# A post-norm decoder layer on one core: x kept on chip, a new order around the transfers, weights prepared inside the first pair

### What is the reference?

```python
def attn(x):                                   # 16 heads, D = 16
    q, k, v = (split(x @ W.T + b) for W, b in ((Wq, bq), (Wk, bk), (Wv, bv)))
    attn = softmax(where(causal, einsum('bhsd,bhtd->bhst', q, k) / sqrt(D), -inf))
    return merge(einsum('bhst,bhtd->bhsd', attn, v)) @ Wp.T + bp
def xattn(query, value):                       # causal mask over (256, 77)
    return einsum('bqv,bvd->bqd', softmax(query @ value.T - 1e9 * masked), value)
def ffn(x):
    scale = maximum(mean(abs(weight)), 1e-5)
    return einsum('bsi,oi->bso', x, clip(round(weight / scale), -1, 1) * scale)
x = layernorm(x + attn(x))
x = layernorm(x + xattn(x, ctx_1024))
x = layernorm(x + ffn(x))
```

### Which lines change?

- x is loaded once per pair, into one of three buffers; the biases are added to it in place after its transposes, and the residual sum reads it there. The load of xres is gone.
- Nearly all slots have new values (those that move the transfers and the matmuls around them are shown), and the loop over pairs is written out.
- The weights wq and wk land under a semaphore of their own; the five weights are transposed and split between the projections of the first pair.
- In the last pair each layer norm's statistics are taken by batch of 256 tokens, not by pair.

```diff
-        xt = sb("xt", [P, KT, E])
+        xt = sb("xt", [P, XBUF, KT, E])
...
-        xres = sb("xres", [P, KT, E])
...
-            with eng.Fori(3, NP - 2) as p:
+            for p in range(3, NP - 2):
...
-        MT_SLOT = {21.75: 0, 27.5: 1, 33.5: 2, 39: 3}
...
-        MROW_SLOT = {19.75: 0, 26.75: 1, 32: 2, 43: 3}
-        AV_SLOT = {7.5: (0, 0), 7.75: (0, 1), 12: (1, 0), 13: (1, 1), 16.5: (2, 0), 19.75: (2, 1),
-                   23.25: (3, 0), 24: (3, 1)}
...
-        STACK_SLOT = {5.5: (0, 0), 8.25: (0, 1), 9.75: (1, 1), 11: (1, 0), 19.5: (2, 0), 22: (2, 1),
-                      23.25: (3, 0), 27.25: (3, 1)}
-        X_SLOT = {2.5: 0}
-        RES_SLOT = {2.25: 0}
...
-        XT_SLOT = {1.5: 0, 3.5: 1}
...
-        QK_SLOT = {5: (0, 0), 6.5: (0, 1), 11.25: (1, 0), 14.25: (1, 1)}
...
-        QK_LOW_SLOT = {5.75: (0, 0), 7.75: (0, 1), 17.5: (1, 0), 20.75: (1, 1)}
-        V_SLOT = {23: 0, 24.25: 1}
...
-        PROJ_SLOT = {8: 0, 10.25: 1}
...
-        SCORE_SLOT = {17.5: 0}
...
-        PT_SLOT = {20.75: 0}
...
-        FFN_SLOT = {28.25: 0, 29.25: 1}
...
-        STORE_SLOT = {36.25: 0, 44.75: 1}
+        MT_SLOT = {21.25: 0, 27.5: 1, 33: 2, 40: 3}
...
+        MROW_SLOT = {20.25: 0, 28.75: 1, 29.75: 2, 33.75: 3}
+        AV_SLOT = {4.25: (0, 0), 7: (0, 1), 13: (1, 0), 13.75: (1, 1), 17.25: (2, 0), 17.75: (2, 1),
+                   22.25: (3, 0), 24.5: (3, 1)}
...
+        STACK_SLOT = {6: (0, 0), 7.5: (0, 1), 7.75: (1, 1), 14.5: (1, 0), 19.75: (2, 1), 23: (2, 0),
+                      26.75: (3, 0), 28.75: (3, 1)}
+        X_SLOT = {7.5: 0}
+        RES_SLOT = {1.5: 0}
...
+        XT_SLOT = {1.75: 0, 4: 1}
...
+        QK_SLOT = {6.5: (0, 0), 9: (0, 1), 11.75: (1, 0), 13: (1, 1)}
...
+        QK_LOW_SLOT = {8: (0, 0), 9.5: (0, 1), 11.75: (1, 0), 17.75: (1, 1)}
+        V_SLOT = {21.25: 0, 23.5: 1}
...
+        PROJ_SLOT = {8: 0, 9.5: 1}
...
+        SCORE_SLOT = {17: 0}
...
+        PT_SLOT = {18: 0}
...
+        FFN_SLOT = {29.75: 0, 30.5: 1}
...
+        STORE_SLOT = {40: 0, 46.5: 1}
...
-            sp.dma_start(xt[:, :, :], x_tiles[:, 0:KT, :]).then_inc(x_in.sem, 16)
-            for i, w in enumerate((wq, wk, wv, wp, wf)):
-                sp.dma_start(w_raw[:, i], w.rearrange("(c p) e -> p c e", p=P)).then_inc(w_in.sem, 16)
+            sp.dma_start(xt[:, 0, :, :], x_tiles[:, 0:KT, :]).then_inc(x_in[0].sem, 16)
+            for i, w in enumerate((wq, wk)):
+                sp.dma_start(w_raw[:, i], w.rearrange("(c p) e -> p c e", p=P)).then_inc(wqk_in.sem, 16)
             with nc.allow_non_contiguous_dma(reason="biases by partition"):
                 for i, b in enumerate((bq, bk)):
-                    sp.dma_start(bqk[:, i, :], b.rearrange("(c p) -> p c", p=P)).then_inc(w_in.sem, 16)
+                    sp.dma_start(bqk[:, i, :], b.rearrange("(c p) -> p c", p=P)).then_inc(wqk_in.sem, 16)
+                for i, w in enumerate((wv, wp, wf)):
+                    sp.dma_start(w_raw[:, 2 + i], w.rearrange("(c p) e -> p c e", p=P)).then_inc(w_in.sem, 16)
...
                     if t in X_SLOT and load:
-                        need_apart(sp, mm_xT, p + 1, 2)
-                        sp.dma_start(xt[:, :, :], x_tiles[:, bass.ds((p + 2) * KT, KT), :])\
-                            .then_inc(x_in.sem, 16)
+                        need_apart(sp, z_ok[0], p + 2 - XBUF, 2)
+                        sp.dma_start(xt[:, (p + 2) % XBUF, :, :], x_tiles[:, bass.ds((p + 2) * KT, KT), :])\
+                            .then_inc(x_in[(p + 2) % XBUF].sem, 16)
                     for pair, a in tails_at(p, t, tail, late):
                         if a in RES_SLOT:
-                            need_apart(sp, z_ok[0], pair - 1, 2)
-                            sp.dma_start(xres[:, :, :], x_tiles[:, bass.ds(pair * KT, KT), :])\
-                                .then_inc(xres_in.sem, 16)
                             need_apart(sp, mm_xav, pair - 1, 2)
...
-                            need(pool, xres_in, pair, 1)
+                            need(pool, mm_xT, pair, 2)
                             if isinstance(pair, int) and pair == 0:
                                 pool.wait_ge(prep_lo, 5)
-                            pool.tensor_tensor(out=xres[:, :, :], in0=xres[:, :, :],
-                                               in1=bias_bc[:, :].unsqueeze(1).to_broadcast([P, KT, E]),
+                            xb = xt[:, pair % XBUF, :, :]
+                            pool.tensor_tensor(out=xb, in0=xb, in1=bias_bc[:, :].unsqueeze(1).to_broadcast([P, KT, E]),
                                                op=ALU.add).then_inc(xres_ok.sem, 1)
                         if a in POW_SLOT:
                             ln = POW_SLOT[a]
-                            need(pool, var_ok[ln], pair, 1)
-                            pool.tensor_tensor(out=rstd[:, ln], in0=vareps[:, ln], in1=neg_half[:, :],
-                                               op=ALU.pow).then_inc(rstd_ok[ln].sem, 1)
-                            need(pool, rstd_ok[ln], pair, 1)
-                            pool.tensor_tensor(out=shift[:, ln], in0=negmean[:, ln], in1=rstd[:, ln],
-                                               op=ALU.mult).then_inc(shift_ok[ln].sem, 1)
+                            n = PB if pair == NP - 1 else 1
+                            for b in range(n):
+                                tiles = slice(KT // n * b, KT // n * (b + 1))
+                                need(pool, var_ok[ln], pair, b + 1)
+                                pool.tensor_tensor(out=rstd[:, ln, tiles], in0=vareps[:, ln, tiles],
+                                                   in1=neg_half[:, tiles], op=ALU.pow).then_inc(rstd_ok[ln].sem, 1)
+                                need(pool, rstd_ok[ln], pair, b + 1)
+                                pool.tensor_tensor(out=shift[:, ln, tiles], in0=negmean[:, ln, tiles],
+                                                   in1=rstd[:, ln, tiles], op=ALU.mult).then_inc(shift_ok[ln].sem, 1)
...
-            for i in range(5):
-                act.wait_ge(prep_mm, i + 2)
+            def weight_high(i):
+                act.wait_ge(prep_mm, i + 1 + (i >= 2))
                 dst = wfT if i == 4 else wT_hi[i]
-                act.activation(dst[:, :, :].rearrange("p c e -> p (c e)"), ps_tail[0][:, :] if i % 2 else ps_head[:, :],
+                act.activation(dst[:, :, :].rearrange("p c e -> p (c e)"), ps_tail[i % 2][:, :],
                                ACT.Copy).then_inc(prep_hi, 1)
 
             def normalize(pair, ln, b):
                 z = ln_tiles[ln]
-                need(act, shift_ok[ln], pair, 1)
+                need(act, shift_ok[ln], pair, b + 1 if pair == NP - 1 else 1)
...
+                    if pair == 0 and (c, i) != (0, 0):
+                        weight_high(2 * c + i + 1)
...
+                    if pair == 0:
+                        weight_high(c)
...
+            def weight_low(i):
                 dve.wait_ge(prep_hi, i + 1)
-                dve.tensor_tensor(out=wT_lo[i][:, :, :].rearrange("p c e -> p (c e)"),
-                                  in0=ps_tail[0][:, :] if i % 2 else ps_head[:, :],
+                dve.tensor_tensor(out=wT_lo[i][:, :, :].rearrange("p c e -> p (c e)"), in0=ps_tail[i % 2][:, :],
                                   in1=wT_hi[i][:, :, :].rearrange("p c e -> p (c e)").bitcast(F32),
                                   op=ALU.subtract).then_inc(prep_lo, 1)
-            dve.wait_ge(prep_mm, 7)
-            dve.tensor_copy(bias_bc[:, :], ps_av[:, 0:E]).then_inc(prep_lo, 1)
+
+            def ternary_weights():
+                dve.wait_ge(w_in.sem, W_IN)
+                step(dve.tensor_reduce(wf_abs[:, :], w_raw[:, 4], axis=AX.XY, op=ALU.add,
+                                       apply_absolute_value=True))
+                dve.wait_ge(prep_mm, 3)
+                step(dve.tensor_scalar(fscale[:, :], ps_av[:, 0:1], 1.0 / (E * E), EPS, ALU.mult, ALU.max))
+                for i, half in enumerate((0.5, -0.5)):
+                    step(dve.tensor_scalar(wf_half[:, i:i + 1], fscale[:, :], half, None, ALU.mult))
+                step(dve.tensor_scalar(wf_q, w_raw[:, 4], wf_half[:, 0:1], None, ALU.is_gt))
+                step(dve.tensor_scalar(wf_n, w_raw[:, 4], wf_half[:, 1:2], None, ALU.is_lt))
+                step(dve.tensor_tensor(out=wf_q, in0=wf_q, in1=wf_n, op=ALU.subtract))
+                for c in range(EC):
+                    step(dve.tensor_scalar(bv_bc[:, c, :], ones[:, :], bv_col[:, c:c + 1], None, ALU.mult))
...
+            def aggregate(pair, ln, tiles, b):
+
+                need_apart(dve, stats_ok[ln], pair, b + 1)
+                for k in range(KT)[tiles]:
+                    last = dve.bn_aggr(mv[:, ln, k, :], bnst[:, ln, k, :])
+                last.then_inc(mv_ok[ln].sem, 1)
+                need(dve, mv_ok[ln], pair, b + 1 if pair == NP - 1 else 1)
+                dve.tensor_scalar(vareps[:, ln, tiles], mv[:, ln, tiles, 1], EPS, None, ALU.add)
```

(203 more changed lines are left out.)

### What does the profiler show before the change?

One profiled execution on the slowest core, in us unless ns is written; L12 is line 12 of the kernel. 1 busy time (PEld: TensorE's weight loads), 2 busy tenths in 40 slices (PEclk: granted clock), 3 DMA queues, 4 the chain that ended last, 5 costly groups with the idle time before them and its releaser, 6 DMA issues.

```text
span 1476.7 us, 46131 instructions
## 1 busy us (share of the span) xinstructions
PE 1338.7 (91%) x13984; PEld 1067.1 (72%) x13984; DVE 1185.0 (80%) x2737; ACT 1060.9 (72%) x2182; POOL 1036.0 (70%) x1730
## 2 busy tenths in 40 slices
PE   4789999999999999999999999999999999999974
PEld 3557777777777777777777777777777877777753
DVE  2558888888888888888888888888888888888862
ACT  2457777777777777887777788777777877777753
POOL 2467777777777777777777777777776777777740
PEclk8899999999999999999999999999999999999975
DMA  3656556655555555565555556556555555555510
GB/s 92 109 114 115 97 114 121 123 108 123 119 95 117 122 117 109 123 126 93 115 115 117 110 123 120 97 115 121 116 116 123 112 99 114 122 115 105 106 34 29
DMA packets 183127, 161.03 MB, mean 109 GB/s; under 512 B 28400, under 2 KB 183089, under 8 KB 183089
## 3 DMA queue, kind: packets, MB, share of 16 engines
q1 hardware_dynamic: 183089, 160.55, 53.9%
HBM read 39.92 MB, written 16.78 MB: 38 GB/s over the span
## 4 chain that ended last, share of the span: by engine, by line
PE 46%; SPq 19%; ACT 11%; DMA 10%; issue 8%; DVE 4%; POOL 1%; ACTq 0%; DVEq 0%; POOLq 0%
SPq L335 12%; PE ps_head L754 10%; DMA stack<-negmax_t 9%; PE ps_av L877 8%; PE ps_st L939 6%; PE ps_max L960 6%; PE ps_tail L754 6%; PE ps_tail L837 4%; ACT p L526 3%; ACT o_sb L499 2%; PE ps_tail L858 2%; ACT parts L547 2%; SPq L328 2%; PE ps_tail L843 1%; ACT probs L575 1%
## 5 line engine op out<-in xcount | busy, mean ns | idle before, releaser
L722 DVE TENSOR_REDUCE rowmax<-ps_max 128x2 f32<-128x512 f32 (+1 forms) x768 | 510.7, 676 | 58.9 <-PE ps_max L960 57.6
L423 POOL TENSOR_SCALAR_AFFINE_SELECT probs<-probs 128x256 f32<-128x256 f32 (+1 forms) x768 | 367.4, 484 | 255.7 <-ACT probs L575 252.1
L575 ACT ACTIVATE probs<-ps_st 128x512 f32<-128x512 f32 x768 | 443.4, 587 | 107.7 <-PE ps_st L939 107.3
L939 PE MATMUL ps_st<-stack 98*128 98x256 bf16 (+1 forms) x2048 | 300.8, 249 | 57.9 <-DMA stack<-negmax_t 55.4
L960 PE MATMUL ps_max<-stack 128*128 128x128 bf16 (+1 forms) x3072 | 309.1, 223 | 6.8 <-DMA stack<-parts 4.7
L960 PEld LDWEIGHTS ps_max<-stack 128*128 128x128 bf16 (+1 forms) x3072 | 211.6, 99 | 62.3 <-issue 33.2
L877 PE MATMUL ps_av<-probs,v_ext 128*32 128x256 f32 (+1 forms) x4096 | 219.2, 338 | 1.6 <-POOL probs L423 1.6
L939 PEld LDWEIGHTS ps_st<-stack 98*128 98x128 bf16 x2048 | 143.6, 99 | 104.6 <-issue 79.0
L558 ACT ACTIVATE parts<-ps_head,bqk 128x512 bf16<-128x512 f32 x128 | 87.2, 681 | 130.3 <-PE ps_head L754 130.3
L877 PEld LDWEIGHTS ps_av<-probs,v_ext 128*32 128x32 f32 x4096 | 110.7, 111 | 86.1 <-issue 27.5
L444 POOL COPY parts<-parts 128x1024 bf16<-128x1024 bf16 x128 | 132.8, 1038 | 45.1 <-ACT parts L558 45.1
(11 more groups left out here) (116 smaller groups left out, 2833.0 us busy)
## 6 DMA issues: line engine op xcount, KB each, us to landing
stack<-parts SPq DMA_DIRECT2D x1024, 96.0 KB, 2.8
xt<-in_x SPq DMA_DIRECT2D x32, 512.0 KB, 4.8
xres<-in_x SPq DMA_DIRECT2D x32, 512.0 KB, 3.8
out<-o_sb SPq DMA_DIRECT2D x64, 256.0 KB, 2.1
ctx_sb<-in_ctx SPq DMA_DIRECT2D x32, 154.0 KB
stack<-zero_rows SPq DMA_DIRECT2D x128, 8.0 KB
stack<-negmax_t SPq DMA_DIRECT2D x128, 8.0 KB
stack<-mask_rows SPq DMA_DIRECT2D x1, 512.0 KB, 8.9
```

What stands on the lines that cost most here:

```text
L423: pool.affine_select(out=part, in_=part, compare_op=ALU.is_ge, fill=0.0, base=0, pattern=[[0, n], [1, P]], channel_multiplier=-1)\
L575: act.activation(probs[:, q % 2, s % 6, :], ps_st[s % 2][:, :], ACT.Exp, scale=SCALE).then_inc(exp_ok.sem, 1)
L722: dve.tensor_reduce(out, ps_max[n % 2][:, :].rearrange("p (j c) -> p j c", c=cols), axis=AX.X, op=ALU.max, negate=True).then_inc(max_ok.se ...
L939: last = pe.matmul(ps_st[s % 2][:, at:at + queries.stop - queries.start], stack[1][0:KROWS + 2, h, keys], stack[0][0:KROWS + 2, h, queries ...
```

### What were the times without the change?

| | |
|---|---|
| time, median of 3 runs (lowest to highest) | 1470.9 us (1461.17 to 1473.76) |
| the profiled execution: its time, its span, mean granted clock | 1478.43 us, 1476.7 us, 0.961 |
| busy: PE, DVE, ACT, POOL | 1338.7, 1185.0, 1060.9, 1036.0 us |
| TensorE's wait for stack<-negmax_t ahead of ps_st (L939) | 55.4 us |
| DMA: moved, share of 16 engines | 161.03 MB, 53.9% |
| xt<-in_x and xres<-in_x, each | 32 issues of 512 KB |
| the chain that ended last | PE 46%, SPq 19%, ACT 11%, DMA 10%, issue 8% |

### What happened to the run time?

The edit saved 4.3% of the run time.

The changed kernel takes 1405.36 us (median of four runs, 1403.05 to 1408.0) against 1469.68 us before: 0.957 of the time, interval 0.9522 to 0.9618. That is 64 us less; 59 were forecast, to 1412.

What follows compares the result with a forecast made beforehand. TensorE was taken to bound the steady state, busy 41.65 of 44 us. From 1470.9 us, 45 (steady pairs), 9 (start) and 5 (end) were subtracted, giving 1411.9 us; predicted 1412, range 1375 to 1458.

Steps and rivals of the forecast that it cites:

- The hole and its size: Steady pairs: TensorE waits 1.7 us per pair for the row behind SyncE's loads; 1.6 us off per pair, 45 us over 28.
- The clock: Steady pairs: granted clock is lower in some (0.96 against 1.00); some of it counted within the 1.6 us per pair.
- The loop: Loop over pairs: writing it out gets no term, as no row shows a cost of it on TensorE's path.
- Two remedies: Steady pairs: dropping the xres load and moving the remaining x load away from the row together take 45 us.
- The counter-case: Steady pairs: later q and k projections delay stack copies, new 4 us hole per pair, about 1521 us; slower by over 1%: 0.09.
- The start: Before the steady part: x's first transposes begin near 9 instead of 24.57 us, part returns as preparation; 9 us gained.
- The end: After the last pairs: the 3.95 us xres load goes, with a little of the layer norms; 5 us gained.
- the new waits: Steady pairs: new short waits of TensorE, subtracted within the 1.6 us per pair without a size of their own.

Runs made afterwards that it cites:

- run 81: Not a label: 81 counts additions in that run, which wrote out the kernel before and issued its three loads behind the row: 1462.51 us.

### Why was the forecast right, and what its sum left out?

The main cause of the gain: before, SyncE issued the 512 KB load of x right ahead (0.57 us) of the second of a pair's four rows of maxima, 8 KB that TensorE's next score matmuls read. The row landed about when x did, 4.4 us after its issue instead of 2.0 (medians), and TensorE stood idle for up to 2.3 us each time, 45.2 us in all between 150 and 1250 us. With the pairs written out and that one load moved behind the row, nothing else, the steady part, from the first to the last reduction of maxima, fell from 1360.6 to 1303.8 us (34.2 us of it by the move, from 1338.0 with the pairs written out alone); the whole change brought it to 1307.2. The changed kernel gets there by another way: it drops the second load of x and moves the first one.

Point by point:

- **The hole and its size: right.** The forecast took 45 us from the steady part, because the row of maxima lands behind the loads. The steady part fell by 53.4 us in the profiled executions, and TensorE's wait for the row from 45.2 to 0.5 us between 150 and 1250 us. The Trainium skill, "DMA: Bandwidth & Descriptors", section "Queues, rings and completion order", says that a DMA engine consumes the descriptors of a ring in order and that a transfer's semaphore increment lands only after every earlier write of that engine. The trace agrees: in the kernel before, this row took 4.0 to 5.0 us with x's load issued 0.57 us ahead of it, and the pair's other rows 2.0 to 2.3 us with no such load near.
- **The clock: right in kind.** The forecast counted some clock without a size of its own. Six matmuls of a projection right behind a hole took 2.67 us at a granted clock of 0.50, the lower of its two levels (1.2 GHz), and 1.45 us in another pair at 1.00. Between 150 and 1250 us the clock fell nine times before the change, each time within 2 us of the end of a hole of 1.7 to 2.2 us (the other holes there brought none), twice with the pairs written out, and never after the change. Its mean there was 0.986 before; an estimate from that is a cost of up to 15 us in the 1100.
- **The loop got no term: its cost was there, but inside the hole.** The forecast said that no row showed a cost of the hardware loop on TensorE's path. With the pairs written out and nothing else the kernel took 0.9884 of the time (0.9838 to 0.993), 17 us, and 22.6 us less from first to last maximum in the profiled executions. SyncE's issuing was 19% of the chain before; in the loop it took 7.47 us from its store to the first of the loads ahead of the row, written out 6.41, so that the loads went out earlier ahead of the row. TensorE's wait for the row fell by 9.6 us and the clock's mean rose from 0.986 to 0.997, by estimate worth 12 us in the 1100: together about the whole of it. So most of the loop's cost lay in the hole and in what follows it, for which the forecast had its 45 us. Whether the loop costs anything once the hole is closed is open; no run moved x's load and kept the loop.
- **Two remedies without a price each.** The forecast gave the gain to the dropped load and to the moved load together. Either is enough. With the pairs written out, moving x's load alone takes 34.2 us from the steady part, all the new slots with both loads of x kept 24.2, and x kept in four buffers with the old slots 38.5. They close the same hole and do not add: the changed kernel, with both, is at 30.8 (1338.0 to 1307.2). The changed kernel with the old slots and a fourth buffer took 1398.52 us, 0.9501 of the time before, against 0.957, with intervals that touch: the rest of the new order won nothing that shows.
- **The counter-case was real but small.** The forecast named later stack copies for the maxima as the way to the slow side, at 4 us per pair. TensorE's wait for them from 150 to 1250 us is 4.2 us in all (10.8 for its weight loads), and it is one of several short waits that came with the new order.
- **The start: mis-sized, 15.1 us instead of 9.** The forecast let the transposes of x begin 15.6 us earlier and gave some 6.6 of that back for the preparation of the weights inside the first pair. The first projection did run 16.0 us earlier, at 13.11 instead of 29.14 us, but only 0.9 came back: from there to the first maximum TensorE was busy for 13.4 of 18.4 us where it had been busy for 9.6 of 17.5, so that most of the preparation fits where TensorE stood idle.
- **The end: 2.8 instead of 5 us.** The load of xres, 3.95 us of the chain before, is gone. From the last maximum to the end it took 69.5 us before, 68.8 with x kept and the norms as before, and 66.7 in the changed kernel. Why the dropped load saved less than it had taken was not followed up.

That the sum, 59 us, came so near the 64 us measured is in part luck: the hole, the clock and the new waits had one figure between them and no sizes of their own, the start was short by 6 us and the end over by 2.

### What carries over to other kernels?

Look at what a queue issues directly ahead of a small transfer that an engine waits for: a 512 KB load there made it land 2 us later and more, and moving the load behind it by one place was worth nearly as much as removing it (34.2 against 38.5 us). A move pulls its consumers along: when the loads were all put behind the row, the addition that needs one of them cost back what was won. When several edits close the same hole, price each alone before keeping all: here the kernel that kept x but not the new order was, if anything, the faster one (1398.52 against 1405.36 us).

### What did the runs show of the hardware?

- A row of 8 KB issued 0.57 us behind a load of 512 KB on the same queue landed 4.38 us after its issue, about when the load did; issued 2.33 us behind it, 2.02 us; with no such load near, 2.0 us (medians).
- Writing out the pairs of the hardware loop, and nothing else, took the recorded instructions from 46131 to 39156, and the transfers of instructions grew from 0.48 to 2.50 MB (0.6% of the DMA engines' time); no row of TensorE's waits names them.
- A VectorE addition on 128x4 took 1.03 us in the run with all loads moved, beginning at 711.84 while GpSimd's subtraction ran from 711.69 to 712.85, and 0.17 us at its shortest. Of the 96 such additions in that run 81 took over 0.2 us, and each of these ended 0.02 to 0.03 us behind a GpSimd instruction. The Trainium skill, "SBUF — State Buffer", section "Who interferes with whom", says that a VectorE instruction in a mode that uses two ports contends with GpSimd for a shared port pair, which the first to issue holds for its whole instruction while the other blocks, and that `tensor_scalar`, as this addition is, can enter such a mode. The trace agrees, as the addition ended at 712.87.
